# Tiles of x brought in through GpSimd's queue, in transfers of fewer than 128 rows

## The chip, the core and the metric

The kernel runs on one core of a Trainium2 chip. The metric is the device time of one execution in microseconds (us); lower is better. Three runs of the kernel before gave 1326.91, 1326.93 and 1327.14 us.

## What is computed

The input `x` has 4096 samples of 32 fields with 64 numbers each, all in 32-bit floats. `W` has one 64x64 matrix for each of the 496 pairs of fields (i, j) with i < j. For each sample and each pair, the vector of field i goes through the pair's matrix and is multiplied element by element with the vector of field j:

```python
xi = x[:, IDX_I, :]
xj = x[:, IDX_J, :]
out = jnp.einsum('bpd,ped->bpe', xi, W) * xj
```

The output holds 4096 x 496 x 64 floats, 520 MB. `x` is 33.6 MB and `W` 8.1 MB, so nearly all the traffic is output.

## The kernel before, in words

The samples are cut into 8 tiles of 512 (`TILES`, `COLS`). Two fields share the 128 partitions and make a "slab" of 512 columns; `x_t` holds the 16 slabs of the current tile, and there is only one such buffer. It is filled in two loads of 8 slabs (`LOADS`, `LOAD_SLABS`), each a transfer of 128 rows (partitions) of 16 KB, 2 MB in all. `w_t` holds all weights, filled once in 8 loads of 128 rows of 7936 bytes.

`STEPS` is a list of 128 steps for a tile, 120 of form "two" and 8 of form "inner". In each step TensorE multiplies weights with slabs of x into one of four slots of PSUM (L225), and VectorE multiplies the result with the receiving slab of x and writes it into `store_ring` (L196 for "two", L192 for "inner"). A step makes one or two blocks of 512 columns; 16 blocks fill one slot of `store_ring`, 4 MB, of which there are four (`STORE_SLOTS`). When a slot is full, SP's queue sends it out as one transfer of 128 rows of 32 KB (L151). There are 124 such stores. VectorE may write into a slot again when the store that read it has landed completely: that is its wait on `stored[...]` ahead of the first block of a slot. At the end SP waits for the last stores (L153).

The first 32 steps of a tile read only the first load of x (group 0). The other 96 read group 1 as well, and of these the last 32 read group 1 alone. Group 0 of the next tile may therefore be loaded as soon as step `load_free[0]` of the current tile is done, and group 1 when the last step is done. Both loads of all tiles are issued from ScalarE's queue (`load_x`, L164), which does nothing else but issue these and the weights. For tiles after the first there are 14 loads; the issue waits on `step_done`, the count of VectorE's finished steps. PE and VectorE each wait on `x_loaded[g]` before the first step of a tile that reads group g.

All transfers, of whichever queue, run on the core's 16 DMA engines. Each row of a transfer is one packet, so each of the 16 moves whole rows.

Of the kernel before, what the change touches and what calls it, by code (L numbers as in the profile page):

```python
# [1 line left out]

# [9 lines left out]
LOAD_SLABS = 8  # L12
LOADS = SLABS // LOAD_SLABS
# [32 lines left out]
def block_pairs(step):  # L46

    if step[0] == "inner":
        k = step[1]
        return [((4 * k + 2, 4 * k + 3), (4 * k, 4 * k + 1))]  # L50
    return [tuple((i, j) for j in fields_of_slab(step[3])) for i in step[1:3]]
# [40 lines left out]
def field_interaction_kernel(nc: bass.Bass, x_dram: bass.AP, w_dram: bass.AP, out_dram: bass.AP):  # L92
    fp32 = mybir.dt.float32
    ALU = mybir.AluOpType

    TILES = x_dram.shape[0]
    N_STEPS = len(STEPS)
    BANKS = 2
    PSUM_SLOTS = 4
    STORE_SLOTS = 4  # L100
    STORES = out_dram.shape[0]
    assert STORES * STORE_BLOCKS == TILES * BLOCKS

    first_block, n = [], 0
    for step in STEPS:
        first_block.append(n)
        n += len(block_pairs(step))

    def slabs_read(step):
        if step[0] == "inner":  # L110
            return {2 * step[1], 2 * step[1] + 1}
        return {step[3], step[1] // 2, step[2] // 2}

    load_free = [max(o for o, s in enumerate(STEPS) if any(m // LOAD_SLABS == g for m in slabs_read(s)))
                 for g in range(LOADS)]
    w_load_end = [max((max(w) + 2 - 1) // W_LOAD_PAIRS for w in W_WINDOWS[:o + 1]) for o in range(N_STEPS)]
    w_load_end = [min(e, W_LOADS - 1) for e in w_load_end]

    def steps_of_blocks(n):

        t, last = divmod(n - 1, BLOCKS)
        return t * N_STEPS + max(o for o in range(N_STEPS) if first_block[o] <= last) + 1

    ctx = ExitStack()
    with ctx:  # L125
        def sem(name):
            return ctx.enter_context(nc.semaphore(name))

        w_t = ctx.enter_context(nc.sbuf_tensor("w_t", [P, W_PAIRS * DIM], fp32))
        x_t = ctx.enter_context(nc.sbuf_tensor("x_t", [P, SLABS, COLS], fp32))  # L130
        store_ring = ctx.enter_context(nc.sbuf_tensor("store_ring", [P, STORE_SLOTS * STORE_BLOCKS * COLS], fp32))
        products = ctx.enter_context(nc.psum_tensor("products", [P, PSUM_SLOTS, BANKS * COLS], fp32))

        x_loaded = [sem(f"x_loaded{g}") for g in range(LOADS)]
        w_loaded = [sem(f"w_loaded{c}") for c in range(W_LOADS)]
        step_ready = sem("step_ready")
        step_done = sem("step_done")
        stored = [sem(f"stored{s}") for s in range(STORE_SLOTS)]

        block = ctx.enter_context(nc.Block())  # L140

        def half(h):
            return slice(h * DIM, (h + 1) * DIM)

        @block.sync
        def _(sp):
            for s in range(STORES):
                slot = s % STORE_SLOTS
                sp.wait_ge(step_done, steps_of_blocks((s + 1) * STORE_BLOCKS))
                at = slot * STORE_BLOCKS * COLS  # L150
                sp.dma_start(out_dram[s], store_ring[:, at:at + STORE_BLOCKS * COLS]).then_inc(stored[slot], 16)  # L151
            for slot in range(STORE_SLOTS):
                sp.wait_ge(stored[slot], 16 * len(range(slot, STORES, STORE_SLOTS)))  # L153

        @block.scalar
        def _(act):
            def load_w(c):
                at = slice(c * W_LOAD_PAIRS * DIM, (c + 1) * W_LOAD_PAIRS * DIM)
                act.dma_start(w_t[:, at], w_dram[c]).then_inc(w_loaded[c], 16)

            def load_x(t, g):
                if t:
                    act.wait_ge(step_done, (t - 1) * N_STEPS + load_free[g] + 1)
                act.dma_start(x_t[:, g * LOAD_SLABS:(g + 1) * LOAD_SLABS, :].rearrange("p m b -> p (m b)"),  # L164
                              x_dram[t, g]).then_inc(x_loaded[g], 16)

            for g in range(LOADS):
                load_x(0, g)
                load_w(g)
            for c in range(LOADS, W_LOADS):  # L170
                load_w(c)
            for t in range(1, TILES):
                for g in range(LOADS):
                    load_x(t, g)

        @block.vector
        def _(dve):
            for t in range(TILES):
                x_seen = 0
                for o, step in enumerate(STEPS):  # L180
                    slot = (t * N_STEPS + o) % PSUM_SLOTS
                    s, q = divmod(t * BLOCKS + first_block[o], STORE_BLOCKS)
                    if q == 0 and s >= STORE_SLOTS:
                        dve.wait_ge(stored[s % STORE_SLOTS], 16 * (s // STORE_SLOTS))
                    while x_seen <= max(slabs_read(step)) // LOAD_SLABS:
                        dve.wait_ge(x_loaded[x_seen], 16 * (t + 1))
                        x_seen += 1
                    dve.wait_ge(step_ready, t * N_STEPS + o + 1)
                    at = (s % STORE_SLOTS * STORE_BLOCKS + q) * COLS
                    if step[0] == "inner":  # L190
                        for h, m in enumerate((2 * step[1] + 1, 2 * step[1])):
                            last = nc.vector.tensor_tensor(  # L192
                                store_ring[half(h), at:at + COLS], products[half(h), slot, h * COLS:(h + 1) * COLS],
                                x_t[half(h), m, :], ALU.mult)
                    else:
                        last = nc.vector.tensor_tensor(  # L196
                            store_ring[:, at:at + 2 * COLS].rearrange("p (q b) -> p q b", q=2),
                            products[:, slot, :].rearrange("p (q b) -> p q b", q=2),
                            x_t[:, step[3]:step[3] + 1, :].to_broadcast([P, 2, COLS]), ALU.mult)
                    last.then_inc(step_done, 1)  # L200

        @block.tensor
        def _(pe):
            for t in range(TILES):
                x_seen = w_seen = 0
                for o, step in enumerate(STEPS):
                    so_far = t * N_STEPS + o
                    slot = so_far % PSUM_SLOTS
                    if so_far >= PSUM_SLOTS:
                        pe.wait_ge(step_done, so_far - PSUM_SLOTS + 1)  # L210
                    if step[0] == "inner":
                        banks = (1, 0)
                        lower, upper = 4 * step[1], 4 * step[1] + 2
                    else:
                        banks = (0, 1)
                        lower, upper = step[1:3]
                    while x_seen <= max(lower, upper) // 2 // LOAD_SLABS:
                        pe.wait_ge(x_loaded[x_seen], 16 * (t + 1))
                        x_seen += 1
                    while t == 0 and w_seen <= w_load_end[o]:  # L220
                        pe.wait_ge(w_loaded[w_seen], 16)
                        w_seen += 1
                    for h, sender in enumerate((lower, upper)):
                        at = W_WINDOWS[o][h] * DIM
                        last = nc.tensor.matmul(products[:, slot, banks[h] * COLS:(banks[h] + 1) * COLS],  # L225
                                                w_t[half(h), at:at + P], x_t[half(h), sender // 2, :],
                                                start=True, stop=True)
                    last.then_inc(step_ready, 1)
# [33 lines left out]
```

## Time and profile before

| | us |
|---|---|
| median of 3 runs | 1326.93 |
| the profiled execution | 1326.91 |
| its span (first to last record) | 1325.1 |
| TensorE busy | 1162.7 |
| VectorE busy | 1181.3 |
| GpSimd busy | 0.2 |

The time of an execution is the span and what lies around it, 1.8 us here. "Busy" is the time in which an engine has an instruction in work; TensorE's and VectorE's lie beside each other. The share of the 16 DMA engines that are at work, and the bytes they move in a second, are given for each fortieth of the span.

### The profile page before, as it was taken

The page shows a single profiled execution, that of the slowest core. Times are in us where ns is not written, and L with a number is a line of the kernel's source. Part 1 is how long each engine was busy: PE and PEld are TensorE (multiplying, and loading weights), DVE is VectorE, ACT ScalarE, POOL GpSimd, SP SyncE. Part 2 cuts the span into 40 slices and gives each one's busy share as a digit, 9 for nine tenths or more (in the row PEclk, how much of TensorE's full clock was granted, in tenths as well). Part 3 has the DMA queues.
Part 4 walks back from the last instruction along what each step waited for, and adds up shares of the span by engine and source line. Part 5 has one row for each costly group of instructions (what it writes and reads, how often), then busy time and mean ns, then how long its engine had stood idle before and what let it go on. Part 6 is the DMA issues. An engine that isn't in the chain of part 4 may idle for free.

```text
span 1325.1 us, 9614 instructions
## 1 busy us (share of the span) xinstructions
PE 1162.7 (88%) x4096; PEld 327.4 (25%) x4096; DVE 1181.3 (89%) x1088; POOL 0.2 (0%) x4
## 2 busy tenths in 40 slices
PE   6999989988898798988889979899899998899890
PEld 2222222222222222222222222222222222222220
DVE  5999989989899798998999979899899998899991
POOL 0000000000000000000000000000000000000000
PEclk9999989999999998999999989999999998999995
DMA  9999999999999999999999999999999999999995
GB/s 394 435 428 431 432 425 431 437 423 425 434 433 433 424 428 428 433 432 424 428 432 433 434 424 427 432 431 433 424 426 431 433 434 421 426 437 429 435 432 247
DMA packets 21355, 562.40 MB, mean 424 GB/s; under 512 B 2368, under 2 KB 2368, under 8 KB 3392
## 3 DMA queue, kind: packets, MB, share of 16 engines
q1 hardware_dynamic: 17856, 520.10, 91.5%
q10 hardware_dynamic: 3456, 41.68, 7.5%
q8 instruction: 32, 0.52, 0.1%
q14 instruction: 11, 0.09, 0.0%
HBM read 41.68 MB, written 520.09 MB: 424 GB/s over the span
## 4 chain that ended last, share of the span: by engine, by line
DMA 59%; DVE 35%; issue 3%; PE 1%; DVEq 0%; ACTq 0%
DMA out_laid<-store_ring 59%; DVE store_ring L196 31%; DVE store_ring L192 4%; DMA w_t<-in_w 1%; PE products L225 1%; DVEq L125 0%; ACTq L164 0%
## 5 line engine op out<-in xcount | busy, mean ns | idle before, releaser
L225 PE MATMUL products<-x_t,w_t 64*128 64x512 f32 x4096 | 1162.7, 654 | 130.1 <-DVE store_ring L196 104.8
L196 DVE TENSOR_TENSOR store_ring<-products,x_t 128x1024 f32<-128x1024 f32 x960 | 1096.0, 1216 | 113.5 <-DMA out_laid<-store_ring 98.3
L225 PEld LDWEIGHTS products<-x_t,w_t 64*128 64x128 f32 x4096 | 327.4, 190 | 964.6 <-DVE store_ring L196 865.0
L192 DVE TENSOR_TENSOR store_ring<-products,x_t 64x512 f32<-64x512 f32 x128 | 87.8, 686 | 2.0
L249 POOL MEMSET const-bfloat16-1.0<- 128x1 bf16 x1 | 0.1, 102 | 0.0
L249 POOL MEMSET const-uint8-127<- 128x1 uint8 x1 | 0.1, 102 | 0.0
L249 POOL MEMSET const-float32-0.0<- 128x1 f32 x1 | 0.1, 99 | 0.2 <-issue 0.2
L249 POOL MEMSET const-float32-1.0<- 128x1 f32 x1 | 0.1, 99 | 0.0
## 6 DMA issues: line engine op xcount, KB each, us to landing
out_laid<-store_ring SPq DMA_DIRECT2D x124, 4096.0 KB, 30.3
x_t<-in_x ACTq DMA_DIRECT2D x16, 2048.0 KB, 20.1
w_t<-in_w ACTq DMA_DIRECT2D x8, 992.0 KB, 20.6
```

Source lines behind the costliest of these rows:

```text
L192: last = nc.vector.tensor_tensor(store_ring[half(h), at:at + COLS], products[half(h), slot, h * COLS:(h + 1) * COLS], x_t[half(h), m, :], ...
L196: last = nc.vector.tensor_tensor(store_ring[:, at:at + 2 * COLS].rearrange("p (q b) -> p q b", q=2), products[:, slot, :].rearrange("p (q ...
L225: last = nc.tensor.matmul(products[:, slot, banks[h] * COLS:(banks[h] + 1) * COLS], w_t[half(h), at:at + P], x_t[half(h), sender // 2, :], ...
L249: nc = _bacc.Bacc("TRN2", target_bir_lowering=False, num_devices=1, dynamic_dma_scratch_size=1024)
```

## The change

The loads of x for tile 0 stay on ScalarE's queue. Those of tiles 1 to 7 move to GpSimd's queue, which was empty. Their waits on `step_done` are the same. Each load of 128 rows is cut into transfers of fewer rows: with n the running number of the load (0 to 13), 96, 22 and 10 rows for n = 0, 120 and 8 rows for odd n, 104 and 24 rows for the other even n. The transfers of one load cover rows 0 to 127 in order. A new set of semaphores, `x_reloaded[g]`, counts 16 for each transfer, and the waits of PE and VectorE ask for the matching count (`x_there`). Bytes, the place of x, the stores and all computation stay as they are.

```diff
+        x_reloaded = [sem(f"x_reloaded{g}") for g in range(LOADS)]
...
+        def reload_rows(t, g):
+
+            n = (t - 1) * LOADS + g
+            sizes = (96, 22, 10) if n == 0 else (120, 8) if n % 2 else (104, 24)
+            ends = list(itertools.accumulate(sizes))
+            return [slice(end - size, end) for size, end in zip(sizes, ends)]
+
+        def x_there(t, g):
+
+            if t == 0:
+                return x_loaded[g], 16
+            return x_reloaded[g], 16 * sum(len(reload_rows(u, g)) for u in range(1, t + 1))
...
-            def load_x(t, g):
-                if t:
-                    act.wait_ge(step_done, (t - 1) * N_STEPS + load_free[g] + 1)
+            def load_first_x(g):
                 act.dma_start(x_t[:, g * LOAD_SLABS:(g + 1) * LOAD_SLABS, :].rearrange("p m b -> p (m b)"),
-                              x_dram[t, g]).then_inc(x_loaded[g], 16)
+                              x_dram[0, g]).then_inc(x_loaded[g], 16)
...
+        @block.gpsimd
+        def _(pool):
             for t in range(1, TILES):
                 for g in range(LOADS):
-                    load_x(t, g)
+                    pool.wait_ge(step_done, (t - 1) * N_STEPS + load_free[g] + 1)
+                    for r in reload_rows(t, g):
+                        pool.dma_start(x_t[r, g * LOAD_SLABS:(g + 1) * LOAD_SLABS, :].rearrange("p m b -> p (m b)"),
+                                       x_dram[t, g, r]).then_inc(x_reloaded[g], 16)
...
-                        dve.wait_ge(x_loaded[x_seen], 16 * (t + 1))
+                        dve.wait_ge(*x_there(t, x_seen))
...
-                        pe.wait_ge(x_loaded[x_seen], 16 * (t + 1))
+                        pe.wait_ge(*x_there(t, x_seen))
```

## Rows read from the trace of the kernel before

**Rows 1.** The page: busy time, and DMA share (tenths) and GB/s in 40 slices.
```profile
PE 1162.7 (88%) x4096; PEld 327.4 (25%) x4096; DVE 1181.3 (89%) x1088; POOL 0.2 (0%) x4
...
DMA  9999999999999999999999999999999999999995
GB/s 394 435 428 431 432 425 431 437 423 425 434 433 433 424 428 428 433 432 424 428 432 433 434 424 427 432 431 433 424 426 431 433 434 421 426 437 429 435 432 247
```

**Rows 2.** The page: DMA queues, packets, MB, share of 16 engines' span.
```profile
q1 hardware_dynamic: 17856, 520.10, 91.5%
q10 hardware_dynamic: 3456, 41.68, 7.5%
q8 instruction: 32, 0.52, 0.1%
q14 instruction: 11, 0.09, 0.0%
```

**Rows 3.** The page: the chain that ended last, share by engine.
```profile
DMA 59%; DVE 35%; issue 3%; PE 1%; DVEq 0%; ACTq 0%
```

**Rows 4.** Waits: who for whom, us in total, times, longest.
```profile
DVE store_ring L196 <- DMA out_laid<-store_ring: 98.3, 72, 5.5
...
SPq L153 <- DMA out_laid<-store_ring: 27.5, 2, 17.9
```

**Rows 5.** Windows: length, PE, PEld, DVE, POOL busy, PEclk, DMA share, GB/s.
```profile
1309.00:1312.00 3.00, 0.00 (x0) 0.00 (x0) 0.00 (x0) 0.00 (x0) 0.50 0.41 175
1312.00:1317.00 5.00, 0.00 (x0) 0.00 (x0) 0.00 (x0) 0.00 (x0) 0.50 0.14 59
1317.00:1325.00 8.00, 0.00 (x0) 0.00 (x0) 0.00 (x0) 0.00 (x0) 0.50 0.05 20
1296.00:1309.00 13.00, 0.00 (x0) 0.00 (x0) 0.73 (x1) 0.00 (x0) 0.55 1.00 431
```

**Rows 6.** Timeline of VectorE, 555 to 601 us: start, us, instruction, idle before.
```profile
555.32 9.14 DVE L196 TENSOR_TENSOR store_ring<-products,x_t 128x1024 f32<-128x1024 f32 x8 [0.67 <-DMA out_laid<-store_ring]
565.18 9.14 DVE L196 TENSOR_TENSOR store_ring<-products,x_t 128x1024 f32<-128x1024 f32 x8 [0.72 <-DMA out_laid<-store_ring]
...
594.81 5.75 DVE L196 TENSOR_TENSOR store_ring<-products,x_t 128x1024 f32<-128x1024 f32 x5 [0.74 <-DMA out_laid<-store_ring]
```

**Rows 7.** The page: DMA issues, KB each, median us from issue to landing.
```profile
out_laid<-store_ring SPq DMA_DIRECT2D x124, 4096.0 KB, 30.3
x_t<-in_x ACTq DMA_DIRECT2D x16, 2048.0 KB, 20.1
```

**Rows 8.** Timeline of ScalarE, 80 to 200 us, and all loads of x.
```profile
124.31 38.22 ACTq L164 DMA_DIRECT2D x_t<-in_x  x2
...
DMA to landing us min/median/max: 7.8/20.1/20.9
```

**Rows 9.** The page: VectorE's groups, busy, mean ns, idle before.
```profile
L196 DVE TENSOR_TENSOR store_ring<-products,x_t 128x1024 f32<-128x1024 f32 x960 | 1096.0, 1216 | 113.5 <-DMA out_laid<-store_ring 98.3
```

More of the change, by code:

```diff
@@ L1 @@
+import itertools
 from contextlib import ExitStack
@@ L159, in load_w @@
                 act.dma_start(w_t[:, at], w_dram[c]).then_inc(w_loaded[c], 16)
-            def load_x(t, g):
-                if t:
-                    act.wait_ge(step_done, (t - 1) * N_STEPS + load_free[g] + 1)
+            def load_first_x(g):
                 act.dma_start(x_t[:, g * LOAD_SLABS:(g + 1) * LOAD_SLABS, :].rearrange("p m b -> p (m b)"),
-                              x_dram[t, g]).then_inc(x_loaded[g], 16)
+                              x_dram[0, g]).then_inc(x_loaded[g], 16)
             for g in range(LOADS):
-                load_x(0, g)
+                load_first_x(g)
                 load_w(g)
```

## The prediction, as it went on record

> **What bounds the kernel now.** I read the busy line first: TensorE 1162.7 us and VectorE 1181.3 us of a span of 1325.1 us, both below 90%. The DMA engines stand at 9 tenths in 39 of 40 slices and move 421 to 437 GB/s in nearly all of them [rows 1]. The queue table says with what: the stores take 91.5% of the 16 engines' time, x and the weights 7.5%, together 99% [rows 2]. The chain of waits gives the transfers out of `store_ring` 59% and VectorE 35% [rows 3], which looks like a shared bound. It is not one: VectorE idles 98.3 us in 72 waits for a store to land [rows 4], and in a quiet stretch it works 9.14 us on the eight steps of a slot and is let into the next slot after another 0.7 us, so one slot takes 9.87 us (565.18 less 555.32, [rows 6]), set by the store and not by VectorE. The bound is the time of the DMA engines.
>
> The last windows show more than a mean can. VectorE's last instruction ends inside the window from 1296 us, so nothing new is issued soon after; up to 1309 us all 16 engines work (share 1.00). Then the share is 0.41 for 3 us, 0.14 for 5 us and 0.05 for 8 us [rows 5]. One engine of 16 is a share of 0.06, so the last 8 us belong to a single engine, and between 1312 and 1317 us there are about two (0.14 x 16 = 2.2). So the engines don't end together: 14 end between 1309 and about 1314 us, a second latest near 1316.6, the latest at about 1324.7. The reader should hold on to this: every load and store gives each engine 8 rows, yet one engine is 10 to 15 us behind the rest at the end, and since a slot is only free when its slowest engine has landed, this one sets the pace of all.
>
> How large can the gain from an even end be? After 1309 us there is left 0.41 x 3 + 0.14 x 5 + 0.05 x 8 = 2.3 us for each of the 16. With perfect balance the span would end near 1312 us instead of 1325, a gain of at most 13 us or 1%.
>
> What makes the one late? The table has 32 packets of "instruction" kind on q8, 0.52 MB, and 11 on q14 [rows 2]. 0.52 MB is 32 packets of 16 KB, as large as rows of x. At the price of a row (0.62 us, worked out below) that is 20 us if all go through one engine, near the lag of 15. That they do is an inference: no row here names an engine.
>
> **The change part by part.** The profiled execution took 1326.91 us, 1.8 us more than its span and equal to the median (1326.93), so sums made on the span need 1.8 us added.
>
> Issue. The 14 loads leave ScalarE's queue, where nothing follows them; 29 transfers (3 + 7 x 2 + 6 x 2) appear on GpSimd's queue, idle for the whole span (0.2 us busy, [rows 1]). No instruction is queued behind them but the next of their kind, and the wait for `step_done` stands as before. Worth nothing by itself.
>
> When x is there. Group 0 of tile 1 is issued at 124.31 us and group 1, at the tile's end, within the 38.22 us that the pair spans; the loads land in 20.1 us, 20.9 at most [rows 8]. Group 0 has these 38 us until the next tile begins; group 1 has 32 steps of 1.14 us (9.14 / 8, [rows 6]), 36 us at least. The cover is 16 to 18 us. An engine now gets up to 9 or 10 rows of a load instead of 8: two more rows, each with a store row between them, are some 4 us. Writing descriptors in GpSimd adds an unknown amount, which the trace of before has no row for: from below 0 (a queue that starts sooner takes nothing off the bound), from above the whole 20.1 us that a load takes now, once more. I take about 3 us, near the small end, since an issue on ScalarE's queue is a small part of that 20.1. Then x lands in 27 us, covered. At 20 more it would be late by 4 to 8 us, and three stores still in the queues (landing 30.3 us after issue, against 9.87 a store, [rows 6, 7]) cover that too. So: 0.
>
> The trap of GpSimd's port was weighed here. VectorE's instructions read `products` and one slab of x [rows 9], and never wait on x in these rows. The Trainium skill, SBUF — State Buffer, section "Who interferes with whom", says that descriptors written by GpSimd are held up while VectorE runs a two-port mode, and that an instruction with a single input in SBUF stays out of it. By that rule the cost is nothing, by its opposite it would fall into the cover just counted.
>
> Price of a row. x and weights take 7.5% of 1325.1 us on each engine, 99.4 us, for 41.68 MB [rows 2]. The 14 moved loads are 14 x 2.097 = 29.4 MB, so 70 us for each engine; with 14 x 8 = 112 rows for each, one row is 0.625 us. The bytes are the same, so the total stays and only its split moves. From above: in the first part the other queue's stores could lose time at each change of queue; the bound is half as much again (0.9 us), which the 1.00 share of busy engines doesn't suggest. I use 0.62. Extra completion writes (15 transfers more, a few bytes each on every engine; a store has 16 of them among its 17856 / 124 = 144 packets, [rows 2]) I take as 0; at 0.05 us each it would be 0.75 us.
>
> Split. A row is one packet and goes whole to one engine. 128 rows are 8 for each. 120 are 7.5 and 104 are 6.5, so they cannot be even; in shares of 8 rows they fill 15 and 13 engines, 24 rows are 2 on each of 12, 8 rows are 1 on each of 8, 96 rows are 6 on all, 22 are 2 on 11 and 10 are 1 on 10. I let each transfer with fewer than 16 shares begin where the one before ended, counting engines 0 to 15. Then the first load moves the beginning by 11 + 10 = 21, that is to 5. From there 120 rows fill all but engine 4, the 8 rows engines 4 to 11, the 104 rows all but 9, 10 and 11, the 24 rows all but 5 to 8; and 15 + 8 + 13 + 12 = 48 = 3 x 16, so each pair of loads begins at 5 again. Added up over the 14 loads: engine 4 gets 76 rows, 9 to 11 get 82 or 83, 5 to 8 get 119, 0 to 3 get 125, and 12 to 15 get 123, against 112 for each before. In time: engine 4 -22 us, 9 to 11 -18, 5 to 8 +4.3, the other eight +6.8 to +8.1.
>
> The Trainium skill, DMA: Bandwidth & Descriptors, section "Why a DMA increments its semaphore by 16 and not by 1", has this dealing: the largest number of engines up to 16 that divides the rows, and for GpSimd's queue a cursor that goes round. It also has an exception with 16 shares of rounded-up size, which would always begin at engine 0. This trace shows only transfers of 128 rows and can't tell.
>
> Sum. The split is fixed on the engines through the whole kernel, and so is the lag that the last windows show. If the late engine is among the four that are relieved, it ends at about 1325 - 18 = 1307 or earlier and is out of the race. Next in line are the others. If the second latest (1316.6) isn't relieved, it ends between 1316.6 + 4.3 = 1320.9 and 1316.6 + 8.1 = 1324.7. If it is, the latest of the rest counts: 1312 to 1314 plus 6.8 to 8.1, 1319 to 1322. The middle of both cases is a span of 1321, so some 1322.5 us in all with what lies around it: 4.4 us or 0.33% faster. Most of the 13 us is not harvested, because the relief (some 30 rows for four engines, where one lags by the worth of 25) puts 7 to 13 rows on each of the others. VectorE then waits less for slots, which is no gain in itself.
>
> **The rivals.**
> 1. *The late engine gets more rows* (slower). If it is one of the other twelve, it gets 7 to 13 rows more: 1326.9 + 4.3 to + 8.1, so 1331.3 to 1335 us. It decides from the first row more, since this engine never has spare time. For it: by mere count twelve of sixteen engines are burdened. Against it: a split that comes back to the same engines after each pair of loads is what would fit a lag that stays on one engine, and at a wrong place it would do nothing else. Beside it stands a rule of the Trainium skill (the same page, section "Latency and other measured facts"): engines 7 and 15 are usually slower than the others. Two late engines is what the last windows show. By that rule engine 7 would get 119 rows and 15 would get 123, +4.3 and +6.8 us, and the time would be 1331 to 1334 us. It lends this rival weight, as no row names the late engine.
> 2. *Shares from engine 0, rounded up* (8 on engines 0 to 14; 7 each on 0 to 13 and 6 on the next). The last engine gets 6 rows in all, 12 to 14 some 98 to 104, the first eight 126. If the late one is the last, 1316.6 + 8.7 gives a time of up to 1327.1, from 1320 on; if it is among the first eight, 1335.6.
> 3. *Nothing moves* (same). The rows are dealt one by one over all 16 through both transfers; then each engine has its 8 rows and the time is 1326 to 1328 us. The same time comes out if the second latest engine gets the largest share (1326.5).
> 4. *x comes late.* If a load took 50 us instead of 20, it would be 14 us late at 14 places; three queued stores less the 9 us of filling the next slot cover about 20 us, so some 0 to 3 us each, 0 to 40 us in all. The cover makes it unlikely.
>
> **How the numbers follow.** A measurement of this kernel tells 0.2%, 2.7 us, from no change. The forecast (late engine relieved) 0.60, of which 0.10 ends within 0.2%, because the second latest takes its place; rival 1 0.20; rival 2 0.06 (a third of it each way); rival 3 0.10; rival 4 0.04. Faster is 0.50 + 0.02 = 0.52, same 0.10 + 0.10 + 0.02 = 0.22, slower 0.20 + 0.02 + 0.04 = 0.26. The likeliest case alone reaches from 1318 to 1326 us. For 8 times in 10 the range goes on into rival 1, up to 1333; below, 1317 is what a second latest engine with relief and a little less than 0.62 us a row would give.
>
> **What would show it.** Right: the last windows of the changed kernel have a shorter tail, from about 1316 to 1321, with several engines in it instead of one; stores per slot in a quiet stretch nearer to VectorE's 9.14 than 9.87; VectorE's wait for stores below 98.3 us; loads of x landing within 36 us and no wait of PE or VectorE for x. Wrong: a tail of one engine longer than 8 us (rival 1), an unchanged tail (rival 3), or waits for x in the table (rival 4). The row price is wrong if the queue of x takes clearly more than 70 of 1325 us on each engine for the 14 loads.

## The result

The changed kernel takes 1344.45 us (median of 4 runs, 1341.75 to 1345.56) against 1326.93 us before: a ratio of 1.0129 with a 95% interval of 1.0117 to 1.0141. It is 17.5 us slower. The forecast was 1322.5 us, faster; the range ended at 1333.

The page of the changed kernel: the busy line, DMA share and GB/s in 40 slices, then the DMA queues (packets, MB, share of 16 engines' span), the groups of VectorE and GpSimd, and the issues.

```profile
PE 1162.4 (87%) x4096; PEld 329.9 (25%) x4096; DVE 1182.2 (88%) x1088; POOL 15.3 (1%) x33
...
DMA  9999999999999999999999999999999999999994
GB/s 395 432 428 433 419 419 434 432 424 425 428 433 431 423 424 425 429 433 426 420 425 435 434 418 417 428 428 432 424 400 420 431 432 411 401 415 435 424 423 210
...
q1 hardware_dynamic: 17856, 520.10, 90.7%
q0 software_dynamic: 2480, 29.36, 5.5%
q10 hardware_dynamic: 1440, 12.32, 2.3%
...
L215 DVE TENSOR_TENSOR store_ring<-products,x_t 128x1024 f32<-128x1024 f32 x960 | 1096.7, 1218 | 127.5 <-DMA out_laid<-store_ring 112.6
...
L192 POOL DMA_DIRECT2D x_t<-in_x x29 | 15.1, 527 | 1139.9 <-DVE store_ring L215 1139.9
...
x_t<-in_x POOLq DMA_DIRECT2D x7, 1920.0 KB, 20.6
x_t<-in_x POOLq DMA_DIRECT2D x6, 1664.0 KB, 18.5
...
x_t<-in_x POOLq DMA_DIRECT2D x6, 384.0 KB, 22.9
...
x_t<-in_x POOLq DMA_DIRECT2D x7, 128.0 KB, 23.4
```

TensorE and VectorE work about as long as before ([rows 1]: 1162.7 and 1181.3 us), and neither of them has a wait for x in this trace. GpSimd's 29 issues take 0.53 us each. The short second part of a load lands 23 us after its issue, well inside the 36 us that the prediction found. VectorE's wait for stores is up from 98.3 us to 112.6 [rows 4]. So neither late x nor a slower engine: the DMA engines are again the bound, and they move fewer bytes a second.

The last windows of the changed kernel (columns as in [rows 5]):

```profile
1310.00:1322.00 12.00, 0.24 (x2) 0.00 (x0) 4.08 (x6) 0.00 (x0) 0.60 0.95 410
1322.00:1326.00 4.00, 0.00 (x0) 0.00 (x0) 0.00 (x0) 0.00 (x0) 0.50 0.72 311
1326.00:1334.00 8.00, 0.00 (x0) 0.00 (x0) 0.00 (x0) 0.00 (x0) 0.50 0.07 29
1334.00:1342.00 8.00, 0.00 (x0) 0.00 (x0) 0.00 (x0) 0.00 (x0) 0.50 0.06 25
```

A share of 0.06 is one engine of 16. It is alone for some 14 us, where it was alone for 8 before. So the late engine did not get less work; it looks as if it got more. And the quiet stretches have not changed. VectorE's timeline of the changed kernel:

```profile
591.59 9.14 DVE L215 TENSOR_TENSOR store_ring<-products,x_t 128x1024 f32<-128x1024 f32 x8 [0.74 <-DMA out_laid<-store_ring]
601.44 9.14 DVE L215 TENSOR_TENSOR store_ring<-products,x_t 128x1024 f32<-128x1024 f32 x8 [0.71 <-DMA out_laid<-store_ring]
```

A slot takes 9.85 us (601.44 less 591.59), as in [rows 6]. The loss is therefore at the loads of x. The trace also has the moment at which each of the 16 engines finishes its part of each store. Here is that of the last of the 16, counted from the start of each span, after less before, for stores in the quiet part of each tile:

```
store          8     22     38     54     70     84    100    123
after-before   0.0   2.7    4.4    6.6    8.5   10.2   13.3   17.5 us
```

Two loads lie between each two neighbours. Between the loads the difference stands still (6.6 us at stores 47 to 55, but for 0.1; 10.2 at 79 to 85), so the loss is made at the loads alone: 1.25 us for each of the 14 on the mean.

### The profile page after: what moved, and what is told of

It reads as the page before. It is cut to its first block, busy times and chain, and to the rows that moved or that the text cites. A ratio compares the mean times of both kernels' runs of the same rounds, so it can differ in the third digit from the quotient of the medians.

```text
span 1342.6 us, 9629 instructions
## 1 busy us (share of the span) xinstructions
PE 1162.4 (87%) x4096; PEld 329.9 (25%) x4096; DVE 1182.2 (88%) x1088; POOL 15.3 (1%) x33
## 3 DMA queue, kind: packets, MB, share of 16 engines
q1 hardware_dynamic: 17856, 520.10, 90.7%
q0 software_dynamic: 2480, 29.36, 5.5%
## 4 chain that ended last, share of the span: by engine, by line
DMA 64%; DVE 30%; issue 3%; PE 1%; DVEq 0%; ACTq 0%
DMA out_laid<-store_ring 64%; DVE store_ring L215 27%; DVE store_ring L211 3%; PE products L244 1%; DMA w_t<-in_w 1%; DVEq L126 0%; ACTq L177 0%
## 5 line engine op out<-in xcount | busy, mean ns | idle before, releaser
L215 DVE TENSOR_TENSOR store_ring<-products,x_t 128x1024 f32<-128x1024 f32 x960 | 1096.7, 1218 | 127.5 <-DMA out_laid<-store_ring 112.6
L192 POOL DMA_DIRECT2D x_t<-in_x x29 | 15.1, 527 | 1139.9 <-DVE store_ring L215 1139.9
```

The source lines that it names most:

```text
L192: pool.dma_start(x_t[r, g * LOAD_SLABS:(g + 1) * LOAD_SLABS, :].rearrange("p m b -> p (m b)"), x_dram[t, g, r]).then_inc(x_reloaded[g], 16)
L215: last = nc.vector.tensor_tensor(store_ring[:, at:at + 2 * COLS].rearrange("p (q b) -> p q b", q=2), products[:, slot, :].rearrange("p (q ...
```

## Where the rows fell

A "share" is what one engine gets of one transfer, and the "completion" is a packet of 4 bytes with which an engine reports that its share is done. The queue table tells how large the shares are without naming an engine. q0 has 2480 packets. 14 loads have 14 x 128 = 1792 rows, and 29 transfers have 29 x 16 = 464 completions. 224 are left, exactly 16 a load. With the cursor of the prediction (equal shares on fewer than 16 engines, each transfer beginning where the one before ended) there would be none over. With 16 shares of rounded-up size, a transfer of 120 rows has 16 x 8 = 128 places, so 8 are empty; 8 rows leave 8 empty of 16, 104 leave 8 of 112, 24 leave 8 of 32, 22 leave 10, 10 leave 6, 96 none. That is 16 for every load, 224 in all: each empty place is a packet of 4 bytes. (The loads that are not cut, in the run pool_whole below, have 2016 = 1792 + 14 x 16 packets: completions only.)

The packets show where the shares lie. On an engine each packet starts 3 or 4 ns ahead of its predecessor's recorded end, so most can be put into 16 rows by their times. Three engines around the load of 284.5 us in the changed kernel (104 and 24 rows; S a row of a store, s its completion, X a row of x, x a packet of 4 bytes on q0, be it an empty place or a completion, in brackets the ns by which a packet is longer than usual, from 100 ns on; the third is cut off at its end):

```
SSsSSSSXSXSXSXSXsXSXSxSXSXSxSSS                                         9 rows of x
SSsSSSSXSXSXSXSXsXSXSxSxSxSxSSS                                         7 rows
SSSSS(415)S(426)xS(403)xsS(365)xS(359)xS(563)xS(412)xS(165)xS(540)xS..  0 rows
```

Twelve engines with 7 + 2 rows, two with 7, one with 6, one with none add up to 128. A cursor would have given 10, 8 and 2. So the dealing is that of my second rival: shares rounded up, both transfers of the load beginning at the same engine. With the first engine as the beginning of all 29 transfers, the first eight engines get 126 rows over the 14 loads, 14 more than before; engines 8 to 11 get 116 to 119, and only the last goes nearly empty (6 rows). The packets were read for this one load in full. That the beginning does not wander shows at the late engine, which can be told by its longer store rows (below): where its packets can be followed through a load (the first and the seventh), it has 9 rows each time. The Trainium skill names both ways (DMA: Bandwidth & Descriptors, section "Why a DMA increments its semaphore by 16 and not by 1"); for GpSimd's direct copies this trace agrees with its exception: 16 rounded-up shares in all 29 transfers, by the number of packets.

A row of x that nothing disturbs takes 0.61 us (611 ns, the median in every run with rows of 16 KB). 14 rows are then 8.6 us. The measured loss is 17.5. The experiments look for the other half, and for the engine that is late.

## The experiments

Theory "split": rows on the late engine. Rivals: "queue" (GpSimd's queue costs by itself), "cut" or "number" (a second transfer costs), and later "places" (an engine that moves rows other than those of a whole load is slower). Each edit is against the changed kernel; where a run is said to be on ScalarE's queue, its loads are issued there as in act_same_cuts. All runs are compared with the kernel before on the same chip. "before" is 1326.94 to 1326.99 us in all of them.

**pool_whole: GpSimd's queue, no cut.**

```diff
-            sizes = (96, 22, 10) if n == 0 else (120, 8) if n % 2 else (104, 24)
+            sizes = (128,)
```

> The 14 loads stay on GpSimd's queue but are not cut: 128 rows each. Theory 'split' (the loss of 17.5 us is in how the rows fall on the engines, 8 or 9 of them where the late engine had 8): the rows are even again, so about 1327 us. Theory 'queue' (loads written by GpSimd cost the late engine about 1.25 us each, however they are cut): about 1344 us. In between, what it lies above 1326.9 is the queue's part and the rest is the cut's.

1326.89 us (ratio 1.0000, 0.9991 to 1.0009). The queue costs nothing that can be measured. "Queue" falls.

**pool_even_cuts: the same queue, an even split in two transfers.** `sizes = (112, 16)`

> GpSimd's queue, each load cut into 112 and 16 rows: 7 rows and 1 row for each of 16 engines, so two transfers as in the changed kernel but an even split. Theory 'split': about 1327 us. Theory 'queue': about 1344 us. A third theory, 'cut' (a second transfer costs by itself, through its own completion and the rows that a short transfer can't overlap): above the uncut run on the same queue, and up to 1344 us.

1334.76 us (1.0062, 1.0047 to 1.0077): 7.8 us, though each engine has its 8 rows. Something in the cut costs besides the split.

**act_same_cuts: the cuts of the changed kernel on ScalarE's queue.**

```diff
-        @block.gpsimd
-        def _(pool):
             for t in range(1, TILES):
                 for g in range(LOADS):
-                    pool.wait_ge(step_done, (t - 1) * N_STEPS + load_free[g] + 1)
+                    act.wait_ge(step_done, (t - 1) * N_STEPS + load_free[g] + 1)
                     for r in reload_rows(t, g):
-                        pool.dma_start(x_t[r, g * LOAD_SLABS:(g + 1) * LOAD_SLABS, :].rearrange("p m b -> p (m b)"),
+                        act.dma_start(x_t[r, g * LOAD_SLABS:(g + 1) * LOAD_SLABS, :].rearrange("p m b -> p (m b)"),
```

> The same cuts as the changed kernel (96, 22, 10; 120, 8; 104, 24), on ScalarE's queue. Theory 'split': this queue gives equal shares to the lowest engines that divide the rows, 120 to 15, 8 to 8, 104 to 13, 24 to 12, so that the first eight get 132 rows in the 14 loads instead of 112; if the late engine is among them, 20 rows of 0.62 us, 12.5 us, so about 1339 us; if it is one of the last three, it gets at most 62 rows and the time falls to 1320 or so. Theory 'queue': even cut like this ScalarE's queue costs nothing, about 1327 us.

1350.86 us (1.0178, 1.0161 to 1.0195), 23.9 us. The first eight engines have 132 rows here. 20 rows are 12.2 us; the rest, 11.7, is more than the 7.8 of the run above, so the expected 1339 us is missed by as much. The late engine is not one of the last three. The packets bear out the shares: an engine writes one completion for its share, and q10 has 508 packets of 4 bytes beside 2048 rows of x and 1024 of weights. 160 belong to the 10 whole transfers, and 348 are left, which is 7 x (15 + 8) + 6 x (13 + 12) + 16 + 11 + 10.

```profile
q10 hardware_dynamic: 3580, 41.68, 7.9%
```

**act_probe_low4: a probe for the place of the late engine.** `sizes = (112, 8, 4, 4)`, ScalarE's queue.

> A probe for the place of the late engine, on ScalarE's queue: 112, 8, 4 and 4 rows, so 7 on all, 1 on engines 0 to 7, 2 on engines 0 to 3. Engines 0 to 3 get 10 rows a load, 4 to 7 get 8, 8 to 15 get 7. Late engine in 0 to 3: 28 rows more, 17 us, 1344 us. In 4 to 7: 1327 us. In 8 to 15: 14 rows less, 8.7 us, 1318 us, if the next engines allow it. Theory 'queue' with rows that don't matter: 1327 us. The changed kernel gives the last engine of all nearly no rows and was slower, which speaks for 0 to 11.

1338.41 us (1.0086, 1.0071 to 1.0101), 11.5 us. That is no clean answer by time: 28 more rows would be 17 and none 0. With a price for the cuts as in pool_even_cuts it fits 8 rows, so 4 to 7. The finishing times of the last store agree: four engines at 1331.2 to 1332.4 us, eleven at 1318.3 to 1320.2, and one at 1335.3. The four in front of it must be 0 to 3, with their 28 rows more, and the late one is none of them.

**pool_cols: two transfers, cut by columns instead of rows.**

```diff
-                    for r in reload_rows(t, g):
-                        pool.dma_start(x_t[r, g * LOAD_SLABS:(g + 1) * LOAD_SLABS, :].rearrange("p m b -> p (m b)"),
-                                       x_dram[t, g, r]).then_inc(x_reloaded[g], 16)
+                    for lo, hi in ((0, 7), (7, 8)):
+                        pool.dma_start(x_t[:, g * LOAD_SLABS + lo:g * LOAD_SLABS + hi, :].rearrange("p m b -> p (m b)"),
+                                       x_dram[t, g, :, lo * COLS:hi * COLS]).then_inc(x_reloaded[g], 16)
```

> GpSimd's queue, each load in two transfers of all 128 rows: 7 slabs (14 KB a row) and 1 slab (2 KB a row). The same bytes and the same number of transfers per load as 112 and 16 rows, but each engine keeps the rows that it has in a whole load. Theory 'number' (a second transfer costs about 0.55 us a load by itself): about 1334.8 us as with 112 and 16 rows, or more, since there are twice the packets. Theory 'places' (an engine that gets rows other than those of a whole load collides with others at SBUF): about 1327 to 1328 us.

1327.36 us (1.0003, 0.9993 to 1.0012).

**pool_halves: cut into 64 and 64 rows.** `sizes = (64, 64)`

> GpSimd's queue, each load cut into 64 and 64 rows, 4 rows for each engine in both. Two transfers, an even split, and the engines again have other rows than in a whole load, in fours rather than in sevens. Theory 'number': about 1334.8 us. Theory 'places': above 1327 as well, by how many rows collide. Together with the split by columns this tells the two apart: if both are at 1334, it is the number; if only this one is slow, the places.

1337.10 us (1.0076, 1.0062 to 1.0090): 10.1 us.

**pool_cols_half: 4 and 4 slabs of all 128 rows**, `((0, 4), (4, 8))` in the loop of pool_cols. (In both, `sizes` is (112, 16) only so that the waits count two transfers.) The control for pool_halves: also two transfers of 1 MB.

> Control for the split into 64 and 64 rows: GpSimd's queue, two transfers of 1 MB for each load again, but all 128 rows with 4 slabs (8 KB) each. Theory 'places': engines keep their rows, about 1327 to 1328 us. Theory 'number': as 64 and 64 rows, 1337 us. Twice as many packets of x (256 instead of 128 a load) are in it, so a few tenths of a microsecond a load would be theirs.

1327.45 us (1.0004, 0.9994 to 1.0013). The same number of transfers, the same bytes in each, the same bytes on each engine as in pool_halves, and 9.7 us are gone. What differs is which rows an engine handles, and that its packets of x are 8 KB instead of 16; pool_cols has packets of 14 KB and is as fast, so their size is not it. "Number" falls, "places" stands. The queue tables say where the time is. First pool_halves, then pool_cols, then pool_even_cuts:

```profile
q1 hardware_dynamic: 17856, 520.10, 90.9%
q0 software_dynamic: 2240, 29.36, 5.6%
```

```profile
q1 hardware_dynamic: 17856, 520.10, 91.5%
q0 software_dynamic: 3136, 29.36, 5.2%
```

```profile
q1 hardware_dynamic: 17856, 520.10, 91.1%
q0 software_dynamic: 2240, 29.36, 5.5%
```

The spans are 1334.2, 1326.2 and 1332.4 us. For the same 29.36 MB, q0's packets hold an engine for 74.7, 69.0 and 73.3 us (0.056 x 1334.2 and so on), in the changed kernel for 73.8 (0.055 x 1342.6). The cuts by rows have fewer packets than the cut by columns, but longer ones: in the packet records a row of x takes 615 ns on the mean before and 614 in pool_whole, 649 in pool_even_cuts, 661 in pool_halves, 659 in the changed kernel. In the changed kernel the stores' packets are longer too: 90.7% of 1342.6 are 1217.7 us an engine against 1212.5 before [rows 2]. On the mean of the engines this is about half of the loss: in pool_even_cuts 34 ns for each of 112 rows, 3.9 of 7.8 us. How the rest comes to the late engine was not separated.

**pool_one_row_more: the price of a row on the late engine.** `sizes = (112, 8, 8)`

> The price of a row on the late engine: 112, 8 and 8 rows on GpSimd's queue, so 9 rows on engines 0 to 7 and 7 on 8 to 15, against 8 on all with 112 and 16 (1334.8 us). The first runs put the late engine among 4 to 6. Theory 'rows and places': 14 rows more at 0.61 us, 8.6 us, so 1343.4 us, about the changed kernel's time. If only the places count, 1335 us.

1343.69 us (1.0122, 1.0105 to 1.0139). Against pool_even_cuts that is 8.9 us for 14 rows, 0.64 us each; whatever the third transfer costs is in this figure. Its q0 has one more check of the dealing: 1792 rows, 42 x 16 = 672 completions, and 8 + 8 empty places a load, 224, make 2688.

```profile
q0 software_dynamic: 2688, 29.36, 5.5%
```

**act_119_once: one load (n = 10), its 119 rows on 7 engines.** `sizes = (119, 9) if n == 10 else (128,)`, ScalarE's queue.

> ScalarE's queue as in the kernel before, 13 loads whole, and one (n = 10) cut into 119 and 9 rows. The largest number up to 16 that divides 119 is 7: engines 0 to 6 get 17 rows, 7 to 15 none; 9 rows go to 0 to 8. So once, engines 0 to 6 get 10 rows more, 7 and 8 seven fewer, 9 to 15 eight fewer. Theory 'the late engine is number 7': it gains 7 x 0.62 = 4.3 us, the first seven lose 6.2 and are still ahead of it: 1322 to 1324 us, and in the packets the late engine is one with a single row of that load. If the late engine is one of 4 to 6, it gets 10 rows more: 1333 us. If cuts alone count and rows do not: 1326.9 plus 0.6.

1334.21 us (1.0057, 1.0045 to 1.0070): 7.2 us, all at this load and the three behind it. I had expected engine 7; that falls. It is one with 10 rows more, so among 4 to 6.

**act_114_once: one load, its 114 rows on 6 engines.** `sizes = (114, 14) if n == 10 else (128,)`, ScalarE's queue.

> One load (n = 10) cut into 114 and 14 rows on ScalarE's queue, the others whole. 114 rows go to engines 0 to 5, 19 each, and 14 rows to 0 to 13: so 0 to 5 get 12 rows more, 6 to 13 seven fewer. If the late engine is 6, it gains 4.3 us less about 1 for the places: 1323 to 1325 us. If it is 4 or 5, it loses 7.4 us and the places: 1335 to 1336 us.

1335.67 us (1.0066, 1.0051 to 1.0081): 8.7 us, 12 rows more (7.3 us) and 1.4 for the places. Not 6: 4 or 5. q10 has 3460 packets here, four more than before: 6 + 14 completions for the cut load in place of 16.

**act_probe_4_5_6.** `sizes = (112, 5, 5, 6)`, ScalarE's queue.

> Which of 4, 5 and 6 it is. ScalarE's queue, 112, 5, 5 and 6 rows: engines 0 to 4 get 10 rows, 5 gets 8, 6 to 15 get 7, in four transfers as in the first probe (1338.4 us, where the late engine had 8). Late engine 4: 28 rows more, 1355 us. Late engine 5: 1338 us. Late engine 6: it has 14 rows fewer, and engines 0 to 4 come last, at 1332 to 1338 us, five of them close together.

1349.23 us (1.0169, 1.0154 to 1.0184). Between both marks: 10.8 us above the first probe, where engine 4 should have added 17 and engine 5 nothing. In the packets, the engine whose store rows are the long ones (below) has 10 rows in the loads that can be read without a gap, four of them, and 8 rows in those of act_probe_low4. Only engine 4 has 8 rows there and 10 here. Then this probe's price for the places is 5.2 us (22.2 less 28 x 0.61) and the first probe's 11.5. The price of the places is no constant; it goes from 5 to 12 us for 14 loads, by the cut.

**act_68_60_once: relief instead of burden.** `sizes = (68, 60) if n == 10 else (128,)`, ScalarE's queue.

> The sign test: relief instead of burden for the late engine. One load (n = 10) cut into 68 and 60 rows on ScalarE's queue, the others whole. 68 rows go to engines 0 to 3, 17 each, 60 rows to 0 to 14, 4 each: engines 0 to 3 get 13 rows more, 4 to 14 four fewer, 15 eight fewer. The three ways of finding it (8 of 10, 8 or 7 rows in the first probe; more rows with 119 and with 114) put the late engine at 4 or 5. It gains 4 x 0.61 = 2.4 us less about 1 for the places, and the first four lose 8 us, from an end near 1312 to 1320: 1325 to 1326 us, a little below the kernel before. If the late engine were one of the first four: 1326.9 plus 8 plus 1, 1336 us. If only the places count: 1328 us.

1325.00 us (0.9986, 0.9977 to 0.9995), 2.0 us below before and 19.5 below the changed kernel. Four rows less for the late engine turn the sign; in the packets the engine with the long store rows has 4 rows of this load. The run's waits and last windows:

```profile
DVE store_ring L213 <- DMA out_laid<-store_ring: 92.9, 71, 5.5
...
PE products L242 <- DMA x_t<-in_x: 6.4, 1, 6.4
```

```profile
1312.00:1316.00 4.00, 0.00 (x0) 0.00 (x0) 0.00 (x0) 0.00 (x0) 0.50 0.19 82
1316.00:1324.00 8.00, 0.00 (x0) 0.00 (x0) 0.00 (x0) 0.00 (x0) 0.50 0.06 25
```

More engines share the tail up to 1316 us than in [rows 5]. TensorE waits once, 6.4 us, for this load of x (21 rows on each of four engines), and the stores that are queued cover it. The gain is real but small, below what the prediction called the limit of a clear change; more of it would take more such loads, each with its price for the places, and the next engine ends only 4 us ahead of the late one.

## Why the prediction was wrong

**The dealing of the rows (the step that failed).** "I let each transfer with fewer than 16 shares begin where the one before ended" has no row behind it. The 224 packets of 4 bytes show 16 rounded-up shares for every transfer, and the packets show them dealt from the same engine on. The cursor would have relieved engine 4, and engine 4 is the late one by all the probes. So the forecast's condition, that the late engine is among the four, held; whether the kernel would then have been faster is not shown, since the price of the places below (5 to 12 us) would have come on top of the forecast gain of 4.4 us. As it is, the same engine gets 14 rows more. I had this case as rival 2 and gave it 0.06, a third of that for a slower end, only because the even pattern of 48 shares looked as if it were made for a cursor. That was an argument from the change, not from the trace.

**The price of a row (right).** 0.62 us; measured 0.64 (pool_one_row_more, third transfer included) and 0.61 for a row that nothing disturbs. The mean of 0.66 in the changed kernel belongs to the next term.

**What a cut costs (the term that was mis-sized).** I counted completions, at most 0.75 us in all, and let rows cost the same wherever they lie. Even cuts cost 7.8 us (112 and 16) and 10.1 us (64 and 64), and 0.4 to 0.5 us when the cut is by columns. With it rival 2 comes out: 8.6 us for rows and 7.8 to 10.1 for the places are 16.4 to 18.7, measured 17.5. Without it, it gave 1335.6 us and the range ended below the result. The agreement is in part luck, as the price of the places is no constant (5 to 12 us).

**The queue, the issue, x in time (right).** pool_whole's 1326.89 us and landings of 23 us show that the move to GpSimd costs nothing measurable here. The Trainium skill's port rule (SBUF — State Buffer, "Who interferes with whom") agrees: nothing was held up beside VectorE's instructions with one input in SBUF.

**One late engine that sets the end (right), and why it is late (wrong).** I put its lag down to the 32 instruction packets on q8. In quiet stretches of the kernel before (60 to 115 us and 1215 to 1280 us), 1482 of 1582 rows of stores take 1213 ns, and 91, about one in 16, take 1239 on the mean (1226 to 1272). They follow each other on one engine: 26 ns for each of 8 rows, 0.2 us a store, which is the 0.19 us by which 9.87 us exceed 8 undisturbed rows (9.68). When the other engines have ended, its rows too take 1213 ns. So this engine is slowed only while the others work; through what stays open. It is not the instruction packets: they take 0.93 us each, 30 us in all, but of the 292 store rows that can be followed before and after them on the same engine, 282 take 1213 ns and one is long. They run on other engines than the late one. The Trainium skill's rule that engines 7 and 15 are the slow ones (DMA: Bandwidth & Descriptors, "Latency and other measured facts") is not borne out: there is one, and counted from the lowest, as that page has ScalarE's queue deal, it is 4. The trace itself names no engine.

**Most of the gain would be given back (not tested).** No run here relieved only engines 4 and 9 to 11.

**Why not only one engine ended later.** All 15 others ended between 1325 and 1328.5 us in the changed kernel, not near 1312. The times at which the engines finish a store show a limit to how far they run ahead of the late one. Before, the first and the last engine are 2.0 us apart at store 8, 8.0 at 54, 13.4 at 100 and 15.8 at the last. In the changed kernel the gap is 1.9 us at store 8, 14.1 at 38 and 18.0 at 54, and then it stands (18.1 at 70, 18.3 at 100); at the last store it is 17.0, as in act_same_cuts, act_probe_4_5_6 and pool_one_row_more. The reason that fits is `store_ring`: its four slots are all full or waiting for the late engine, so the others run dry and it paces them all. No run changed the number of slots. Spare capacity on the other engines was worth nothing from there on.

## What to carry to other kernels

Where the DMA engines are the bound, look at the tail of the trace before anything else: its windows tell whether one engine is late, and then its rows set the time, as long as no other is loaded by more than its lead. Before you move rows to other engines, find out how the queue deals them, with one short run and the packet count in the queue table, and test which engine is the late one by giving it more and by giving it less. If a transfer must be cut beside a full stream of stores, try a cut by columns before one by rows: 0.4 to 0.5 us against 8 to 10 here.

## What the hardware showed that was not expected

- GpSimd's queue deals 16 rounded-up shares from the first engine on and fills empty places with packets of 4 bytes (224 in 14 loads). On the engine that has only such packets, most store rows beside them take 0.2 to 0.6 us more each. The packets of 4 bytes are not shown to be the cause: on the engines with 7 rows they lengthen nothing, and in act_119_once, which has no empty places, an engine without rows of x has store rows that are 0.37 to 0.46 us longer too.
- ScalarE's queue takes the largest divisor up to 16 as the number of engines: 119 rows went to 7 (packets of that load: 18 rows on several, 0 or 1 on the others), and the 348 completions in act_same_cuts fit for all its 29 transfers. The Trainium skill (DMA: Bandwidth & Descriptors, section "Why a DMA increments its semaphore by 16 and not by 1") has it so, and puts them on the lowest engines; the times of all probes fit that.
- Rows of x cost 5 to 12% more (647 ns in act_probe_low4, 661 in pool_halves, 686 in act_same_cuts, against 615) when an engine gets other rows than in a transfer of all 128. Collisions at SBUF's side are a guess; no run separated them from an effect at the side of memory.
- One engine of 16 runs its store rows 26 ns (2%) slower than the others (1239 against 1213 ns), and only while they run.
